# The last graph layer normalizes each tile for the feed-forward part; x plus bias goes through DRAM

### What is the reference?

```python
    for i in range(N_LAYERS):                       # _L0_gnn_ref
        h = x @ W[i]
        msg = h[row] * norm[:, None]
        h = jax.ops.segment_sum(msg, col, num_segments=n) + b[i]
        mu = jnp.mean(h, axis=-1, keepdims=True)
        var = jnp.mean((h - mu) ** 2, axis=-1, keepdims=True)
        h = (h - mu) * jax.lax.rsqrt(var + LN_EPS) * gamma[i] + beta[i]
        x = jax.nn.relu(h)
...
    def step(h, _):                                 # _L0_ffn_ref, 30 times
        h = h + 0.01 * jnp.tanh(h)
        h = h * jax.nn.sigmoid(h)
        h = _layernorm(h, ln_w, ln_b)
        h = jnp.einsum('bsc,dc->bsd', h, W) + b
        return (h, None)
...
    x = x + _L0_gnn_ref(_layernorm(x, axis=-1), L0_gnn_W, ..., edge_index)
    x = x + _L0_ffn_ref(_layernorm(x, axis=-1)[None], L0_ffn_ln_w, ..., L0_ffn_b)[0]
```

### What was edited?

1. The third layer makes `y` for a tile in a small buffer, takes its statistics, and writes the normalized and scaled rows to `state`, which is now `scan_h`. The block that normalized all 49 tiles, and `rstd_of_rows("y", 1)`, are gone.
2. POOL adds the bias to `y` in `yb`; ScalarE's queue stores that to DRAM (`resid_tab`). SyncE loads all of it into `resid` at the start of the feed-forward part. VectorE's adds of the bias at that place are gone.
3. The general path is one block, `uncounted_layers`, ahead of `counted_layers`, with one condition for each engine and meetings inside. Before, it was spread over three blocks ahead of the layers and ten blocks behind them, with `rstd_of_rows("y", 1)` after those.
4. `scale_up`, `scale_down` and `b_up` are made in the block that totals the degrees.

```diff
-            with nc.Block() as block:
+            with nc.Block(no_gpsimd_drain=True) as block:
                 @block.vector
                 def _(dve):
                     nc.vector.tensor_reduce(part_sum[:, :], degs[:, :], AX.X, ALU.add).then_inc(total_made, 1)
+                    for i in range(L):
+                        nc.vector.tensor_scalar(scale_up[:, i, :], dinv[:, :], sigma[:, i, 0:1], None, ALU.mult)
+                        nc.vector.tensor_scalar(scale_down[:, i, :], dinv[:, :], sigma[:, i, 1:2], None, ALU.mult)
+                    nc.vector.tensor_scalar(b_up[:, :], b_scan[:, :], UP, None, ALU.mult)
                     dve.wait_ge(total_done, 1)
...
+                                    t = k - 2
+                                    if i == L - 1 and is_tile(t):
+                                        act.wait_ge(yb_made, t + 1)
+                                        act.dma_start(resid_tab[bass.ds(t * P, P), :], yb[:, r % 2, :])\
+                                           .then_inc(yb_stored[r % 2], 16)
...
+                        def normalize(k, u):
+
+                            base = 7 * k
+                            mean_y, var_y = y_mv[:, u, 0:1], y_mv[:, u, 1:2]
+                            dve.wait_ge(y_stat, base + 1)
+                            v.tensor_tensor(y_tiny[:, 0:1], y_sums[:, 1:2], y_sums[:, 4:5], ALU.subtract).then_inc(y_stat, 1)
+                            v.scalar_tensor_tensor(y_tiny[:, 1:2], y_sums[:, 2:3], D * EPS, y_sums[:, 5:6], ALU.add, ALU.add)\
+                             .then_inc(y_stat, 1)
+                            dve.wait_ge(y_stat, base + 3)
+                            v.scalar_tensor_tensor(mean_y, y_tiny[:, 0:1], -0.5, y_sums[:, 1:2], ALU.mult, ALU.add)\
+                             .then_inc(y_stat, 1)
+                            v.scalar_tensor_tensor(y_tiny[:, 2:3], y_tiny[:, 0:1], 0.25, y_tiny[:, 0:1], ALU.mult, ALU.mult)\
+                             .then_inc(y_stat, 1)
+                            dve.wait_ge(y_stat, base + 5)
+                            v.scalar_tensor_tensor(y_tiny[:, 3:4], y_tiny[:, 1:2], 1.0 / D, y_tiny[:, 2:3], ALU.mult, ALU.add)\
+                             .then_inc(y_stat, 1)
+                            dve.wait_ge(y_stat, base + 6)
+                            v.tensor_scalar(var_y, y_tiny[:, 3:4], UP ** -2, None, ALU.mult).then_inc(y_stat, 1)
+                            dve.wait_ge(y_rstd, k + 1)
+                            v.tensor_scalar(row(state, k), y[:, u, :], mean_y, y_rs[:, u:u + 1],
+                                            ALU.subtract, ALU.mult)
...
-                                            v.scalar_tensor_tensor(row(state, k), xr[:, u, :], 0.0, x_in[:, u, :],
+                                            if not isinstance(k, int) or k >= 2:
+                                                dve.wait_ge(yb_made, k - 1)
+                                            v.scalar_tensor_tensor(y[:, u, :], xr[:, u, :], 0.0, x_in[:, u, :],
                                                                    ALU.max, ALU.add).then_inc(y_ch, 1)
-                                            dve.wait_ge(y_ch, 4 * k + 3)
-                                            dve.sem_inc(y_ch, 1)
-                                            v.bn_stats(row(stats6, k), row(state, k))
+                                            dve.wait_ge(y_ch, 3 * k + 3)
+                                            v.bn_stats(y_sums[:, :], y[:, u, :]).then_inc(y_stat, 1)
+                                            normalize(k, u)
...
                                         nc.gpsimd.tensor_tensor(rstd[:, bass.ds(t, 1)], variance(t), neg_half[:, 0:1],
                                                                 ALU.pow).then_inc(tile_rstd, 1)
+                                        if i == L - 1:
+                                            pool.wait_ge(y_ch, 3 * t + 3)
+                                            if not isinstance(t, int) or t >= 2:
+                                                pool.wait_ge(yb_stored[u], (t - u) * 8)
+                                            nc.gpsimd.tensor_tensor(yb[:, u, :], y[:, u, :], b_scan[:, :], ALU.add).then_inc(yb_made, 1)
+                                            pool.wait_ge(y_stat, 7 * t + 7)
+                                            nc.gpsimd.tensor_tensor(y_rs[:, u:u + 1], y_mv[:, u, 1:2], neg_half[:, 0:1],
+                                                                    ALU.pow).then_inc(y_rstd, 1)
...
+        uncounted_layers()
         counted_layers()
-        for i in range(L):
-            layer_product(i)
-            layer_sum(i)
-            rstd_of_rows(f"l{i}", i, False)
...
-        rstd_of_rows("y", 1)
         h_stack.close()
-        resid = state
-        scan_h = sb(root, "scan_h", [P, T, D])
...
-                nc.vector.tensor_scalar(b_up[:, :], b_scan[:, :], UP, None, ALU.mult)
-                nc.vector.tensor_scalar(rstd[:, :], rstd[:, :], UP, None, ALU.mult).then_inc(up_made, 1)
-                dve.wait_ge(up_made, 1)
-                for t in range(T):
-                    nc.vector.tensor_scalar(scan_h[:, t, :], resid[:, t, :], mv[:, t, 0:1], rstd[:, t:t + 1],
-                                            ALU.subtract, ALU.mult)
+        scan_h = state
+        resid = sb(root, "resid", [P, T, D])
...
-                    for g in range(G):
-                        a = slice(g * TS, (g + 1) * TS)
-                        v.tensor_tensor(resid[:, a, :], resid[:, a, :], b_scan[:, :].unsqueeze(1).to_broadcast([P, TS, D]),
-                                        ALU.add).then_inc(resid_made, 1)
-                    dve.wait_ge(resid_made, G)
                     pipeline(dve, S, 8, SLOTS, stage, G)
...
                 def _(sp):
+                    for u in range(2):
+                        sp.wait_ge(yb_stored[u], 16 * len(range(u, T, 2)))
+                    sp.dma_start(resid[:, :, :], resid_tab.rearrange("(t p) d -> p t d", p=P)).then_inc(resid_loaded, 16)
```

More of the change, by code:

```diff
@@ L94, in build_gnn_ffn @@
         b_scan = sb(root, "b_scan", [P, D])
+        b_up = sb(root, "b_up", [P, D])
         flag = sb(root, "flag", [1, 1], I32)
@@ L106, in build_gnn_ffn @@
         h_tab = dram("h_tab", [T * P, D], F32)
+        resid_tab = dram("resid_tab", [T * P, D], F32)
         gnn = root.enter_context(ExitStack())
@@ new lines, in build_gnn_ffn, with variances @@
+        half = sb(gnn, "half", [P, T])
+        def variances(dve, small, base):
+            v = nc.vector
+            v.tensor_tensor(mv[:, :, 0], stats6[:, :, 1], stats6[:, :, 4], ALU.add).then_inc(small, 1)
+            v.tensor_tensor(half[:, :], stats6[:, :, 1], stats6[:, :, 4], ALU.subtract).then_inc(small, 1)
+            v.tensor_tensor(mv[:, :, 1], stats6[:, :, 2], stats6[:, :, 5], ALU.add).then_inc(small, 1)
+            dve.wait_ge(small, base + 3)
+            v.tensor_scalar(mv[:, :, 0], mv[:, :, 0], 0.5, None, ALU.mult).then_inc(small, 1)
+            v.scalar_tensor_tensor(half[:, :], half[:, :], 0.25, half[:, :], ALU.mult, ALU.mult).then_inc(small, 1)
+            v.tensor_scalar(mv[:, :, 1], mv[:, :, 1], 1.0 / D, EPS, ALU.mult, ALU.add).then_inc(small, 1)
+            dve.wait_ge(small, base + 6)
+            v.tensor_tensor(mv[:, :, 1], mv[:, :, 1], half[:, :], ALU.add).then_inc(small, 1)
@@ L442, in build_gnn_ffn, with roots @@
+        def roots(pool, small, base):
+            pool.wait_ge(small, base + 7)
+            nc.gpsimd.tensor_tensor(rstd[:, :], mv[:, :, 1], neg_half[:, :], ALU.pow).then_inc(rstd_ready, 1)
         xr_made, y_made = sem("xr_made"), sem("y_made")
@@ L444, in build_gnn_ffn, with _ @@
             sem(s) for s in ("x_made", "x_turned", "xt_copied", "prod", "hi_made", "lo_made", "input_steps"))
-        rstd_of_rows("x", 0)
+        with nc.Block() as block:
+            @block.vector
+            def _(dve):
+                variances(dve, stat_steps, 0)
+            @block.gpsimd
+            def _(pool):
+                roots(pool, stat_steps, 0)
         h_stack = gnn.enter_context(ExitStack())
@@ L685, in build_gnn_ffn @@
         src_col = strips[:, 1, :].bitcast(I32)[:, 0:CH]
[L686 to L757, removed]
-                                v.tensor_scalar(hot_row[:, u, :], iota_h[:, 0:P], row_f[:, bass.ds(k, 1)], None, ALU.is_equal)
-                                v.tensor_scalar(hot_tile[:, u, :], iota_h[:, 0:T], tile_f[:, bass.ds(k, 1)], None,
-                                                ALU.is_equal).then_inc(onehots_ready, 1)
-                        chunks(0, True)
-                        with dve.Fori(1, CH // U) as it:
-                            chunks(it, False)
-                        dve.wait_ge(deg_done, 1)
-                        v.tensor_copy(degs[:, :], deg_ps[:, :]).then_inc(split_done, 1)
@@ L833, in build_gnn_ffn @@
-        deg1_made, dinv_made = sem("deg1_made"), sem("dinv_made")
-        with nc.Block() as block:
```

(169 more changed lines are left out.)

468 lines of the change are left out of this document (314 added, 154 removed).

### Where does the old version spend its time?

The page is one execution under the profiler, slowest core; times in us unless marked ns, Lnnn a source line. Parts: engine busy times, 40 slices in busy tenths (PEclk is TensorE's granted clock), DMA queues, the critical chain, the costliest instruction groups (busy, mean ns, idle before and its releaser), DMA issues. The chain is left out here.

```text
span 4131.8 us, 73676 instructions
## 1 busy us (share of the span) xinstructions
PE 3765.5 (91%) x21504; PEld 2515.9 (61%) x21505; DVE 2371.1 (57%) x6888; ACT 1635.8 (40%) x2438; POOL 1899.7 (46%) x1641
## 2 busy tenths in 40 slices
PE   0388887799999999999999985999999999999999
PEld 0255555444444444444444434888888888888888
DVE  4699999322222222222444437777777777777776
ACT  0366666211111111111000004666666666666665
POOL 1366676211111111111111115777777777777776
PEclk8799999899999999999999997999999999999999
DMA  6244444433332433333444420000000000000001
GB/s 139 52 141 129 144 128 142 164 137 139 140 140 93 172 138 133 135 138 127 169 167 158 162 88 1 0 0 0 0 0 0 0 0 0 0 0 0 0 0 62
DMA packets 176182, 344.80 MB, mean 83 GB/s; under 512 B 121715, under 2 KB 150885, under 8 KB 151040
## 3 DMA queue, kind: packets, MB, share of 16 engines
q1 hardware_dynamic: 144170, 255.31, 18.5%
q10 hardware_dynamic: 19062, 87.47, 5.4%
q0 software_dynamic: 12896, 1.38, 0.7%
HBM read 255.56 MB, written 88.51 MB: 83 GB/s over the span
## 5 line engine op out<-in xcount | busy, mean ns | idle before, releaser
L1481 PE MATMUL h_ps<-w_scan,zt 128*128 128x256 f32 x5880 | 1411.6, 380 | 0.0
L1481 PEld LDWEIGHTS h_ps<-w_scan,zt 128*128 128x128 f32 x5880 | 1055.3, 191 | 108.5
L1010 PE MATMUL acc<-h_split,strips 128*128 128x512 f16 x4802 | 1049.3, 381 | 19.3 <-DMA strips<-count_tab 18.1
L1447 POOL TENSOR_TENSOR h<-h,scan_h 128x1792 f32<-128x1792 f32 x210 | 840.8, 4004 | 18.7 <-ACT h L1375 18.7
L1409 DVE SCALAR_TENSOR_TENSOR scan_h<-h_ps,zrs,b_up 128x256 f32 (+1 forms) x1421 | 621.6, 473 | 391.6 <-PE h_ps L1481 389.3
L1010 PEld LDWEIGHTS acc<-h_split,strips 128*128 128x128 f16 x4802 | 469.9, 98 | 585.9 <-DMA strips<-count_tab 12.8
L1067 ACT ACTIVATE low<-acc 128x256 f32<-128x256 f32 x147 | 56.3, 383 | 1482.7 <-PE acc L1010 1482.7
L1114 DVE TENSOR_TENSOR total<-acc,low 128x256 f32<-128x256 f32 x147 | 62.4, 425 | 869.4 <-POOL low L1165 869.4
L592 PE MATMUL win_ps<-hot_key,hot_src 128*128 128x294 f16 x2156 | 387.6, 316 | 165.9 <-DVE hot_key L563 134.4
L1010 PE MATMUL acc<-state,strips 128*128 128x512 f16 x2401 | 528.4, 380 | 6.9 <-DMA strips<-count_tab 5.7
L1165 POOL TENSOR_TENSOR low<-low,own 128x256 f32<-128x256 f32 x147 | 106.5, 725 | 915.2 <-ACT low L1067 915.2
(11 more groups left out here) (144 smaller groups left out, 2303.8 us busy)
## 6 DMA issues: line engine op xcount, KB each, us to landing
strips<-count_tab SPq DMA_DIRECT2D x147, 1568.0 KB, 6.5
count_tab<-strip ACTq DMA_DIRECT2D x49, 1568.0 KB, 5.4
ev<-key_tab SPq DMA_DIRECT2D x686, 2.0 KB, 1.7
ev<-key_tab POOLq DMA_DIRECT2D x392, 2.0 KB, 1.9
state<-in_x_dram SPq DMA_DIRECT2D x1, 6144.0 KB
x_in<-in_x_dram ACTq DMA_DIRECT2D x48, 128.0 KB, 6.7
out_dram<-scan_h SPq DMA_DIRECT2D x6, 896.0 KB
key_tab<-keys SPq DMA_DIRECT2D x1, 1664.0 KB, 13.2
```

Source lines behind the costliest of these rows:

```text
L1010: last = nc.tensor.matmul(acc[r][:, :], strips[:, r, s * P:(s + 1) * P], h_ab[i % 2][:, s, :], start=s == 0, stop=s == T - 1)
L1447: nc.gpsimd.tensor_tensor(h2[:, u, :, :], h2[:, u, :, :], scan_h[:, bass.ds((k % G) * TS, TS), :], ALU.add).then_inc(h2_done, 1)
L1481: last = nc.tensor.matmul(h_ps[j][:, a * D:(a + 1) * D], zt[:, u, 4 * j + 2 * a + c, :], w_scan[:, c, :], start=c == 0, stop=c == KC - 1)
```

### How fast was the old version?

| What | us |
|---|---|
| median of 3 runs | 4139.1 |
| the profiled execution | 4133.44 |
| its span | 4131.8 |
| TensorE (PE) busy in the span | 3765.5 (91%) |
| TensorE busy from 2600 to 4100 us | 1500.00 of 1500 |
| TensorE busy from 2459 to 2520 us | 4.50 of 61 |
| one operation of POOL in the third layer: L1165 (low) | 0.72 |
| one operation of POOL in the third layer: L1161 (own) | 0.67 |
| landing of a strip (L995), median | 6.5 |

### Faster or slower?

Faster: a run takes 1.3% less time than it did.

The kernel after takes 4082.7 us, the median of 4 runs (4080.54 to 4084.16), against 4135.76 us before, the median of 4 runs in the same comparison; the ratio is 0.9873, 95% interval [0.9857, 0.9889].

| stretch | before, us | after, us | change, us |
|---|---|---|---|
| start of the span to the first layer matmul | 776.85 | 779.50 | +2.65 |
| first layer matmul to the end of the last statistics | 1689.28 | 1687.81 | -1.47 |
| end of the last statistics to the first tanh | 39.70 | 2.44 | -37.26 |
| first tanh to the end | 1625.97 | 1612.55 | -13.42 |

A forecast was written before the change was run, and what follows sets the result against it. The prediction took TensorE to set the pace in the third layer and the feed-forward part, standing still between them. Its terms, 36 + 5 + 3 - 8 = 36 us gained, gave 4103 us, range 4091 to 4124.

The forecast's parts named there:

- 36 us from the gap behind the layers: Between the last statistics and the first tanh: the tanh could start near 2469.6 instead of 2505.83, 36 us earlier.
- 5 us from the bias adds: Start of the feed-forward part: VectorE's 21.2 us add goes, but overlaps the pipeline's filling, so only 5 us gained.
- -8 us: Third layer: the second chain makes the loop about 10.7 us against TensorE's 10.57; lag over 49 tiles about 8 us.
- 3 us from two boundaries and the scale operations ahead of the layers: Ahead of the layers: of 4.10 us over three boundaries, two and the scale operations leave the path, about 3 us.
- Stores of the biased rows and their reload: Biased rows stored to DRAM and loaded again for the feed-forward part: both have slack; no time was charged.

### Why the prediction fell short of the gain

The direction was right and the gain too small: 36 us were forecast, and the change brought 53 us between the medians and 49.5 us between the profiled spans. The main cause of the measured outcome is that TensorE stands still 48.3 us less around the start of the feed-forward part (65.7 us before, 17.4 after). It has three sources, each isolated by leaving something out of the kernel before:

- The pass that took the statistics of all 49 tiles, their power (8.19 us) and 49 normalizations (15.9 us) is gone from between the layers and the feed-forward part. With the other two sources taken out of the kernel before, that pass kept the first tanh 26.79 us behind the last statistics; with the change it is 2.44 us. This is worth 24.4 us.
- The blocks of the general path that were stepped over there are gone: VectorE's wait of 13.24 us fell to 0.31 us when that path was left out of the kernel before (4116.27 us, ratio 0.9963 [0.9951, 0.9976], with the blocks ahead of the layers in it). This is worth 12.9 us.
- VectorE's adds of the bias at the start of the feed-forward part are gone: with them alone left out, the kernel before took 4119.5 us, 0.9966 [0.9954, 0.9979], about 14 us. From the first tanh to the end the change itself shortened the trace by 13.4 us. Of these about 11 are TensorE standing still; in the rest it was busy, with more matmuls at the lower clock before the change than after it.

Point by point:

- **36 us from the gap behind the layers**, where one tile's chain and one block boundary were to replace the stepping over blocks and the pass over all tiles. Right: 37.26 us. The last tile's chain took 2.14 us (forecast 2), the boundary 0.30 us (forecast 1.5).
- **5 us from the bias adds, as they overlap the filling of the feed-forward pipeline.** This step failed, and was the largest miss: they were worth 13.4 us. ScalarE and TensorE do run ahead for two stages while VectorE adds. But POOL's next operation in program order needs the first statistics, and VectorE could not start these until 2527.09, behind its adds. POOL stood 12.98 us, and with it everything behind the second stage; TensorE stopped once more, for 9.22 us, and its next matmuls ran at the lower clock (granted 0.50). While the adds ran, POOL's own first two operations also took 9.82 us instead of 7.92.
- **-8 us, because the third layer's loop is slightly longer than TensorE's tile, so that a lag collects over 49 tiles.** This failed too: no lag came, and the stretch from the first layer matmul to the last statistics is 1.47 us shorter, by less TensorE busy time for as many matmuls. The loop was taken as 10.7 us against TensorE's 10.57 (0.13 us over 49 tiles would be 6.4 us, not 8); it is about 9.5 us. Two durations had been taken too long. The way from the first VectorE operation of a tile to the second statistics is 5.70 us (2430.51 to 2436.21), not the 6.38 us of the tile that the forecast read; half of this is the first normalization, 0.41 us where it had been 0.75 beside a POOL operation. From there to the end of the second power it is 2.13 us, not the 2.7 us that the forecast comes to. With one more POOL add of 0.72 us per tile the time grew by 2.8 us in a single run, and with three more (2.14 us) by 44.8 us: a lag does collect once the loop is longer than TensorE's tile, but the kernel after is about 1.1 us short of that.
- **3 us from two boundaries and the scale operations ahead of the layers.** This failed: from the flag to the first strip load it is 6.27 us, 6.02 before, and the scale operations, moved ahead of the flag on VectorE, made the flag 0.37 us later. The forecast gave the one block that replaced three no cost for its size; it costs 5.2 us to step over (without it, 1.07 us). The Trainium skill states, in "Runtime: NRT & Kernel Launch", section "Instruction fetch mechanics", that a taken branch to a place outside the instructions at hand makes the engine fetch them before it goes on. The large block, at 5.2 us, is slower to step over than a small one (12.93 us for ten behind the layers, about 1.3 each), as that rule would have it; that a fetch is the cause was not shown here.
- **Stores of the biased rows and their reload have slack.** Right: the tanh starts 0.30 us after the last tile, and TensorE has no wait for the reload.

The terms as measured, 37.26 for the gap, 13.42 for the feed-forward part, 1.47 for the layers and -0.62 ahead of them, give 51.53 us; the counting of edges, 2.03 us later in the profiled run of after, leaves the 49.5. The forecast's first term held, and its three others missed: two of them (the adds and the lag) too low for the gain by 8 us each, the third too high by 3 to 4 us, which hid part of the miss.

### What carries over to other kernels?

An operation that an engine does while the next stage "fills anyway" can be taken as free only if no other engine stands behind it in program order: follow each in-order engine to its first instruction that needs the result, and see what lies behind that instruction. Before a loop is called full, add up its period from the shortest form of each operation in the trace, since operations that ran beside another engine's can get shorter when the order changes, as a normalization did here (0.41 us where it had been 0.75); spare operations per round on the suspected engine, one more and then three more, bound the slack. A block that is never run still costs its step, and a large one here as much as three small ones (5.2 against 4.95 us with the operations between them), so look for a place where engines wait for something else; no such place was tried here.

### What did the runs show of the hardware that was not expected?

The same kind of normalization, a VectorE operation of 128x256, takes 0.41 us alone and longer beside `own`, a POOL operation of 128x256 that prepares the next tile: before, it ran beside `own` (POOL from 2369.49, VectorE from 2369.56) and took 0.75 us; after, the first one of the tile runs alone in 0.41 us, and the second, beside `own`, takes 0.63 us, or 0.69 us beside an added POOL add. An operation on 128x1 took 0.32 to 0.40 us beside `yb`, POOL's add of the bias, and like ones 0.16 us elsewhere, while the statistics beside `yb` kept 0.43 us. It goes both ways: two POOL operations took 9.82 us beside VectorE's bias adds and 7.92 us when these were left out. The Trainium skill states, in "GPSIMD Engine Reference", section "Key points", that GpSimd shares its SBUF interfaces with VectorE, with contention for VectorE operations in a two-port mode or with two SBUF inputs; the normalization's 0.63 to 0.75 us against 0.41 agree with sharing.
